# Layer 1's feed-forward part works on pairs of node blocks, with one wide product and four wide gelus a pair

**Trace summary.** The page is one execution under the profiler, slowest core; times in us unless marked ns, Lnnn a source line. Parts: engine busy times, 40 slices in busy tenths (PEclk is TensorE's granted clock), DMA queues, the critical chain, the costliest instruction groups (busy, mean ns, idle before and its releaser), DMA issues. The chain is left out here.

```text
span 1362.2 us, 27211 instructions
## 1 busy us (share of the span) xinstructions
PE 1011.6 (74%) x6771; PEld 919.2 (67%) x6771; DVE 1065.5 (78%) x2749; ACT 840.8 (62%) x2617; POOL 906.6 (67%) x1001
## 2 busy tenths in 40 slices
PE   2647677667666667778997788888788788787684
PEld 1346677566566567667876687787787787786673
DVE  5738778778778778785665888988988988889576
ACT  1425766776776775764551566766766766756675
POOL 3477777777777777722347777777777777773254
PEclk9978878898898896778998898998998998988798
DMA  6476456555555555440124666666666666664001
GB/s 177 131 170 198 155 193 199 160 188 198 163 186 195 159 189 196 152 169 1 39 91 136 221 194 207 214 194 214 207 200 216 211 193 219 211 202 141 1 1 48
DMA packets 100397, 222.70 MB, mean 163 GB/s; under 512 B 34859, under 2 KB 49482, under 8 KB 96669
## 3 DMA queue, kind: packets, MB, share of 16 engines
q0 software_dynamic: 39936, 109.11, 27.9%
q1 hardware_dynamic: 57511, 109.45, 23.3%
q10 hardware_dynamic: 2806, 2.45, 0.6%
HBM read 185.19 MB, written 35.74 MB: 162 GB/s over the span
## 5 line engine op out<-in xcount | busy, mean ns | idle before, releaser
L490 POOL DMA_INDIRECT KV<-kv_table,idx x832 | 812.5, 977 | 263.6 <-issue 251.3
L787 PE MATMUL PS<-QT,OHT 128*128 x1664 | 386.0, 319 | 165.9 <-DVE OHT L1088 137.0
L787 PEld LDWEIGHTS PS<-QT,OHT 128*128 128x128 f32 x1664 | 303.4, 226 | 186.9 <-issue 185.3
L788 PE MATMUL PS<-QT,OHT 128*128 x1664 | 373.2, 312 | 0.0
L619 ACT ACTIVATE AGG<-AGG,PC,RCS x800 | 309.3, 387 | 2.6 <-ACT AGG L615 1.8
L788 PEld LDWEIGHTS PS<-QT,OHT 128*128 128x128 f32 x1664 | 302.6, 227 | 0.0
L1106 DVE TENSOR_TENSOR PR<-KV,PS 128x512 f32<-128x512 f32 x208 | 140.6, 676 | 117.7 <-DMA KV<-kv_table,idx 115.9
L833 PE MATMUL PS<-OH,KV 128*128 128x128 f32 x1600 | 210.2, 281 | 3.0 <-DVE OH L1208 1.2
L615 ACT ACTIVATE AGG<-PS 128x127 f32 x800 | 207.8, 260 | 0.4 <-issue 0.2
L833 PEld LDWEIGHTS PS<-OH,KV 128*128 128x128 f32 x1600 | 196.5, 197 | 9.0 <-issue 5.9
L611 ACT ACTIVATE PC<-PS 128x4 f32<-128x4 f32 x200 | 33.5, 168 | 245.3 <-PE PS L833 233.8
(11 more groups left out here) (174 smaller groups left out, 1327.1 us busy)
## 6 DMA issues: line engine op xcount, KB each, us to landing
REL<-rel_dram SPq DMA_DIRECT2D x52, 512.0 KB, 4.4
window_dram<-OH SPq DMA_DIRECT2D x25, 1024.0 KB
OH<-window_dram SPq DMA_DIRECT2D x50, 512.0 KB, 5.8
KV<-kv_table,idx POOLq DMA_INDIRECT x832
EA<-in_edge_batch SPq DMA_DIRECT2D x52, 256.0 KB, 4.4
kv_table<-KV SPq DMA_DIRECT2D x50, 128.0 KB, 1.7
GATES<-edge_gates SPq DMA_DIRECT2D x8, 208.0 KB, 8.5
window_dram<-KV SPq DMA_DIRECT2D x1, 1024.0 KB
```

Source lines behind the costliest of these rows:

```text
L490: g.indirect_dma_start(KV[:, s, j, :], None, kv_table, bass.IndirectOffsetOnAxis(ap=idx[:, s, j:j + 1], axis=0)).then_inc(gathered[s][hh], 16)
L787: te.matmul(o, OHT[:, q // 2, 0, e0:e0 + P], QT[:, ds(blk, P)], start=True, stop=False)
L788: last = te.matmul(o, OHT[:, q // 2, 1, e0:e0 + P], QT[:, ds(blk + P, P)], start=False, stop=True)
```

**Starting point.**

| | before |
|---|---|
| median of 3 runs | 1362.34 us (1360.8 to 1365.42) |
| profiled execution, its own time | 1363.91 us |
| its span | 1362.2 us |
| mean granted TensorE clock | 0.886 |
| TensorE busy | 1011.6 us (74%) |
| VectorE busy | 1065.5 us (78%) |
| ScalarE busy | 840.8 us (62%) |
| GpSimd busy | 906.6 us (67%) |

**Task.**

```python
conv = agg.reshape(n, D) + x @ Wskip + bskip
h = _ln(conv + x, g1, b1)
ffn = jax.nn.gelu(h @ Wf1 + bf1, approximate=False) @ Wf2 + bf2
return _ln(ffn + h, g2, b2)
...
x = _layernorm(x + _L1_gnn_ref(x, edge_index, edge_attr_64, ...), axis=-1)
```

**Change tried.** Layer 1's `widen`, `gelus`, `turned2` and `narrow` are replaced by forms on pairs of blocks. One `widen_pair` makes four products of 256 columns into two banks, and pairs alternate between banks 2, 3 and banks 4, 5. `gelus_pair` makes four gelus of 256 columns. `narrow_of_pair` stays per block. In the step loops `turned2` runs 3 steps earlier, the gelus 2, `normal2` 2, `affine` 2, the quads' `residual`, `shift_of` and `inverse_root` 2; on TensorE the order within a step is attention, widen, turn, narrow as before, with widen on even steps alone. Layer 0 is left as it was.

```diff
--- before.py
+++ after.py
@@ -145,6 +145,8 @@
         xn2 = [tail[:, 8 + k, 0:D] for k in range(2)]
         hT2 = [tail[:, 8 + k, D:2 * D] for k in range(2)]
         hL = [tail[:, 10 + k, 0:D] for k in range(2)]
+        gT_pair = [tail[:, 4 * k:4 * k + 4, :] for k in range(2)]
+        hT2_pair = [tail[:, 8 + 2 * k:10 + 2 * k, D:2 * D] for k in range(2)]
         last_windows = KV[:, (G - SLOTS) % SLOTS, 0:J // 2, :].rearrange("p j d -> p (j d)")
         kv_flat = KV[:, :, :, :].rearrange("p s j d -> p (s j d)")
         pr_flat = PR[:, :, :].rearrange("p a n -> p (a n)")
@@ -534,10 +536,10 @@
                             inverse_root(1, *quads[(s - 1) // 4])
                         if quad_ended(s - 6):
                             inverse_root(2, *quads[(s - 6) // 4])
-                        if in_nodes(s + 1):
-                            affine(s + 1)
-                        if quad_at(s + 8) and s >= 0:
-                            inverse_root(0, *quad_at(s + 8))
+                        if in_nodes(s + 3):
+                            affine(s + 3)
+                        if quad_at(s + 10) and s >= -2:
+                            inverse_root(0, *quad_at(s + 10))
 
 
         @block.scalar
@@ -695,6 +697,22 @@
                         sc.activation(gT[k][:, c, :], PS[2 + k][:, c * P:(c + 1) * P], ACT.Gelu,
                                       bias=bf1[l][:, c:c + 1]).then_inc(S["gelu_ready"], 1)
 
+                def turned_pair(n):
+                    p = n // 2
+                    act.wait_ge(*done("tp2_ready", NB + n + 1))
+                    act.wait_ge(*done("hidden_ready", NB + p - 1))
+                    sc.activation(hT2_pair[p % 2][:, n % 2, :], turned2_of, ACT.Identity, bias=gb[:, 7:8],
+                                  scale=gb[:, 6:7]).then_inc(S["ht2_ready"], 1)
+
+                def gelus_pair(p):
+                    w = min(2, NB - 2 * p) * P
+                    act.wait_ge(*done("hidden_ready", NB + p + 1))
+                    act.wait_ge(*done("ffn_ready", NB + 2 * p - 2))
+                    for c in range(4):
+                        bank = PS[2 + 2 * (p % 2) + c // 2]
+                        sc.activation(gT_pair[p % 2][:, c, 0:w], bank[:, c % 2 * 2 * P:c % 2 * 2 * P + w], ACT.Gelu,
+                                      bias=bf1[1][:, c:c + 1]).then_inc(S["gelu_ready"], 1)
+
                 def next_turned(n):
                     act.wait_ge(*done("tp_ready", NB + n + 1))
                     sc.activation(AGG[:, n * P:(n + 1) * P], turned_of, ACT.Copy).then_inc(S["ht_ready"], 1)
@@ -723,13 +741,13 @@
                         if in_nodes(s - 6):
                             next_turned(s - 6)
                 else:
-                    for s in range(-5, NB + 11):
-                        if in_nodes(s + 1):
-                            turned2(s + 1)
-                        if in_nodes(s):
-                            gelus(s)
-                        if in_nodes(s + 5):
-                            normal2(s + 5)
+                    for s in range(-7, NB + 11):
+                        if in_nodes(s + 4):
+                            turned_pair(s + 4)
+                        if s % 2 == 0 and in_nodes(s + 2):
+                            gelus_pair(s // 2 + 1)
+                        if in_nodes(s + 7):
+                            normal2(s + 7)
                         if in_nodes(s - 11):
                             normalise_last(s - 11)
 
@@ -922,6 +940,26 @@
                         last = te.matmul(ffn_of, gT[k][:, c, :], W2[l][:, c, :], start=(c == 0), stop=(c == 3))
                     last.then_inc(S["ffn_ready"], 1)
 
+                def widen_pair(p):
+                    w = min(2, NB - 2 * p)
+                    pe.wait_ge(*done("ht2_ready", NB + 2 * p + w))
+                    pe.wait_ge(*done("gelu_ready", 4 * (NB + p - 1)))
+                    if p == 1:
+                        pe.wait_ge(*done("last_copy", 2 * J))
+                    for c in range(4):
+                        bank = PS[2 + 2 * (p % 2) + c // 2]
+                        o = bank[:, c % 2 * 2 * P:c % 2 * 2 * P + w * P].rearrange("p (b n) -> p b n", b=w)
+                        last = te.matmul(o, W1[1][:, c * P:(c + 1) * P], hT2_pair[p % 2][:, 0:w, :], start=True, stop=True)
+                    last.then_inc(S["hidden_ready"], 1)
+
+                def narrow_of_pair(n):
+                    p, k = n // 2, n % 2
+                    pe.wait_ge(*done("gelu_ready", 4 * (NB + p + 1)))
+                    pe.wait_ge(*done("ffn_added", NB + n))
+                    for c in range(4):
+                        last = te.matmul(ffn_of, gT_pair[p % 2][:, c, k * P:(k + 1) * P], W2[1][:, c, :], start=(c == 0), stop=(c == 3))
+                    last.then_inc(S["ffn_ready"], 1)
+
                 def next_turn(n):
                     pe.wait_ge(*done("xn_ready", NB + n + 1))
                     pe.wait_ge(*done("ht_ready", NB + n))
@@ -947,6 +985,17 @@
                                          start=False, stop=(m == w - 1))
                     last.then_inc(S["skip_ready"], w)
 
+                if l:
+                    for s in range(-4, NB):
+                        if quad_at(s + 11) and s >= -3:
+                            attention(*quad_at(s + 11))
+                        if s % 2 == 0 and in_nodes(s + 2):
+                            widen_pair(s // 2 + 1)
+                        if in_nodes(s + 4):
+                            turn2(s + 4)
+                        if in_nodes(s):
+                            narrow_of_pair(s)
+                    continue
                 for s in range(-2, NB + 7):
                     if quad_at(s + 9) and s >= -1:
                         attention(*quad_at(s + 9))
@@ -1466,16 +1515,17 @@
                             next_keys_values(s - 8)
                             next_queries(s - 8)
                     else:
-                        if quad_at(s + 7) and s > 0:
-                            shift_of(0, *quad_at(s + 7))
+                        if quad_at(s + 9) and s > -2:
+                            shift_of(0, *quad_at(s + 9))
                         if in_nodes(s - 5):
                             scale_last(s - 5)
                         if in_nodes(s - 6):
                             add_input(s - 6)
                         if quad_at(s - 10):
                             shift_of(2, *quad_at(s - 10))
-                    if quad_at(s + 8) and s >= 0:
-                        residual(*quad_at(s + 8))
+                    lead = 10 if l else 8
+                    if quad_at(s + lead) and s >= 8 - lead:
+                        residual(*quad_at(s + lead))
 
 
 FIRST_WEIGHTS = 3
```

**Estimate beforehand.** VectorE's in-order waits were taken to set the feed-forward stage's pace late, TensorE and ScalarE early. A pace gain of 6 us against 3 to 4 us of slower start gave 2.5 us less, 1359.8 us, range 1354.5 to 1365.5.

**Effect.** About level: a run takes 0.43% more time than it did.

The changed kernel takes 1370.15 us (median of 14 runs, 1367.29 to 1374.59), the kernel before in the same comparison 1365.86 us (14 runs, 1360.80 to 1368.73). The ratio is 1.0043 with a 95% interval of 1.0029 to 1.0057: about 5.9 us slower (4.0 to 7.8).

A forecast was written before the change was run, and what follows sets the result against it.

The forecast's parts named there:

- 6 us gained in the pace: Layer 1's feed-forward stage: 24 steps in 53 us in place of 59.0, 6 us less.
- 3.5 us lost in the start: Start of layer 1's feed-forward stage: it fills slower before the first narrow product, some 3 to 4 us.
- Four engines are nearly level: Last 80 us, layer 1's feed-forward: between 1330 and 1340 us TensorE busy 9.29 of 10 us, VectorE 8.65, ScalarE 8.87.
- ScalarE's saving is mostly off the path: Layer 1's gelus: wider ones save 0.36 us a node, some 9 us of ScalarE, mostly without shortening the kernel.
- The estimate of the wide gelu: ScalarE, layer 1: 386 ns for 256 columns, so a pair costs 1.55 us in place of 2.26.
- TensorE saves almost nothing: TensorE, layer 1's feed-forward: it keeps its columns, so the change saves it almost nothing.
- I expect 2.2 us a node, 53 us for 24 steps: Layer 1's feed-forward adds: 2.2 us a node in place of 2.46, 6 us less over 24 steps.
- The part on the leads: Layer 1: earlier affine removes GpSimd waits (3.7 us); residual quads, two steps earlier, use VectorE's 4.65 us idle before the first add.
- The waits for GpSimd: Layer 1's feed-forward: 0.62 us once a quad, 6 quads, 3.7 us, taken away by the earlier affine.
- The start fills slower ... some 3 to 4 us: Before the first narrow product: four turns and two wide products at a granted clock of 0.64, costing 3 to 4 us.
- The strongest way to the other side: Layer 1: VectorE sets the pace, TensorE and VectorE wait for each other, late start stays: 1366 us; no separate chance given.

The follow-up runs named there:

- the leads alone: Kernel before, without pairs; layer 1's residual quads, transposes, roots and shifts two steps earlier, affine one: 1363.44 us, ratio 0.9986 against the kernel before.
- the three kernels with both blocks turned first: Changed kernel with both blocks turned and copied before the gelus: everywhere (1362.91 us), from block 4 on (1368.37 us), everywhere with gelus of 128 columns (1364.49 us).

**Why the prediction was wrong.**

Forecast was 1359.8 us, 2.5 us faster. Measured was 5.9 us slower (ratio 1.0043, interval 1.0029 to 1.0057). The forecast was made up of 6 us gained in the pace and 3.5 us lost in the start; by the traces the pace gained nothing (59.02 and 59.10 us from the first to the last add) and the start lost 6.2 us. The forecast also stood on 1362.34 us, the median of three runs of the kernel before; over 14 runs it is 1365.86.

The main cause is the place of one instruction on ScalarE. A wide product needs the turned copies of both its blocks, and the copy of the odd block stood behind the four gelus of the pair before and a `normal2`. With both blocks of a pair transposed, each into its own half of the bank, and copied ahead of the gelus, and nothing else changed, the kernel was level with the one before (ratio 1.0005, 0.9990 to 1.0019): 5.2 of the 5.9 us are gone. The order acts in two ways. In the start the second wide product waits for it. The first add of a feed-forward result comes 15.1 us after the stage's first `normal2` in place of 8.9; of these 6.2 us some 2.2 are the way over the odd copy, and 3.4 are the greater width of two products at the half clock. With both turned first the add comes after 9.8; 2.5 us of that gain lie behind the start of the second wide product, where TensorE ran near the full clock in place of the half clock. In the pace it closes a ring over TensorE and ScalarE of 4.85 us a pair, later 5.23; with the ring cut, the stretch from the first to the last add falls from 59.1 to 56.6 us.

Point by point:

- "Four engines are nearly level" between 1330 and 1340 us holds for three; GpSimd was busy 5.59 of the 10 us.
- "ScalarE's saving is mostly off the path": as a statement on the width of the gelus in a well-ordered pair this was right, as a statement on this kernel wrong. With the ring in place, gelus of 128 columns made the changed kernel 6.4 us slower still (12.3 against 5.9 us over the kernel before); with the ring cut the same edit cost nothing (1.0 us under the kernel before, against 0.7 over it, with intervals that overlap). The gelus had been put on the path by the change.
- The estimate of the wide gelu, 1.55 us for four: the trace has 1.56. TensorE saves almost nothing by the wide product: four of 256 columns at the full clock take from 1300.01 to the next transpose at 1301.85, 1.84 us, where two times four of 128 took 0.89 each.
- "I expect 2.2 us a node, 53 us for 24 steps": the step that failed first. It was 59.1 us, 2.46 us a node. I took VectorE's gaps as the thing that would close and did not follow ScalarE's order round one pair. The part on the leads had the right mechanism and too large a size: the leads alone, with no pairs and the affine one step earlier, brought 56.1 us for the 24 steps, 2.9 us less and not 6, and 1.9 us in the kernel's time (0.1 to 3.7). The waits for GpSimd, counted as six of 0.62 us, were four with 2.5 us in all; the leads alone took them away, while in the changed kernel VectorE still had two such waits with 2.4 us in all.
- "The start fills slower ... some 3 to 4 us": the right mechanism with too small a size, 6.2 us. I counted four turns and two wide products; left out was that the second product would wait 1.65 us for the odd copy, and that it would still run at the half clock. The granted clock was 0.51 from 1278.7 to 1293.9 us, near the 1.2 GHz level, and both wide products took 3.78 us by the trace where those later take 1.99. With the copies first, the second one started with less idle time before it (0.90 us) and took 2.00 us, near the full clock. Of the 6.2 us the two wide products hold 3.4 (3.58 us each from start to the next transpose, in place of 1.87 for four products of 128 columns), the way over the odd copy 2.2.
- That an earlier first add is worth its time was taken for granted. It is not: with the first narrow product put before the second wide one, the first add came 5.4 us sooner and the kernel stayed 6.5 us over the kernel before (4.1 to 9.0). Where the wide products came sooner too, as with both blocks turned first, the time fell.
- The strongest way to the other side was said to be TensorE and VectorE waiting for each other through the one bank of the narrow result, 1366 us. The kind of failure was right, the pair of engines was not: the wait that closed the ring was between TensorE and ScalarE. The forecast rival came up only once the ring was cut: TensorE then waited 6.7 us for VectorE's adds and VectorE 4.2 us for TensorE's narrow products.

Left open: how the 1.9 us of the leads divide among the residual quads, the transposes and the affine, and whether pairs with a good order are worse than the leads alone at all (+0.7 and -1.9 us, with intervals that overlap); how the 5.2 us divide between start and pace, and how much of the start's part is the clock's.

**What to carry to other kernels.**

When work is batched, walk one full period of the new order through each in-order engine: an operand that used to be made just in time may now stand behind the batch's own long instructions. Here an instruction of 0.48 us behind 1.43 us of gelus and 0.39 us of `normal2` decided some 5 us. If after a change all engines of a stage have room and the pace did not improve, look for a ring in the timeline, row by row from one releaser to the next, and move the short producer ahead of the long consumer before judging the batching itself. Here a saving on ScalarE counted only inside the ring, so try such a saving with the ring and without.

**What the runs showed of the hardware.**

A wait of some 2 us on TensorE was followed by a stretch at the half clock in five of the six executions that had one (1.85 to 2.32 us). In the changed kernel the narrow product waited for an add; this is its timeline:

```profile
1319.64 1.13 PE L960 MATMUL PS<-W,KV 128*128 128x128 f32 x8 [1.99 <-DVE Y L1438]
...
1320.61 3.32 PE L952 MATMUL PS<-KV,W 128*128 128x256 f32 x8
```

And these are its windows, with the stretch of the stage's start ahead of them:

```profile
1278.70:1293.90 15.20, 11.79 (x36) 8.93 (x37) 3.35 (x17) 7.52 (x20) 5.55 (x11) 0.51 0.00 1
1317.40:1325.00 7.60, 5.62 (x28) 4.62 (x27) 5.41 (x26) 3.52 (x11) 4.65 (x9) 0.78 0.00 0
1325.00:1330.00 5.00, 4.27 (x29) 3.61 (x28) 4.31 (x20) 3.56 (x11) 2.59 (x6) 1.00 0.00 0
```

The same wide product that takes 1.99 us took 3.32, one of the twelve pairs was 6.65 us long, and the clock was back at 1.00 from 1325 us. A wait on another engine can so cost its own length and some 1.3 us more. The kernel before has the same after a wait of 1.85 us (its narrow product took 1.87 us in place of 1.13), and so have the three kernels with both blocks turned first, after 2.31 and 2.32 us. But the kernel with the narrow product first had no such stretch after a wait of 2.00 us, so the length of the wait does not settle it:

```profile
1307.42 1.87 PE L922 MATMUL PS<-W,KV 128*128 128x128 f32 x8 [1.85 <-DVE Y L1389]
...
1317.92 1.13 PE L960 MATMUL PS<-W,KV 128*128 128x128 f32 x8 [2.00 <-DVE Y L1440]
```

The first row is of the kernel before, the second of the one with the narrow product first. In the start of the changed kernel TensorE was busy 11.79 of 15.2 us and the granted clock stayed at 0.51.

The Trainium skill, "TensorE: Matmul & The Clock Gate", section "Part 1: The HAM clock gate (the "warmup" mystery)", says that the throttled state is the default and that activity releases it. The later stretch agrees with it: the clock fell after TensorE's wait of 1.99 us and was back at 1.00 from 1325 us, with TensorE at work between. In the start the trace shows a clock that was not released for 15 us, with gaps of 0.55, 0.64 and 1.65 us in TensorE's work.

Three kernels with the ring cut, with different starts (9.8, 15.3 and 10.9 us) and different gelus, had stretches of 56.64, 56.65 and 56.63 us from the first to the last add. Once the two engines wait for each other in one fixed order, the stretch repeats itself that exactly, and it does not make up for a late start.
